# Shared-expert work, slot indices and combining placed elsewhere among the expert groups

**Profile.** The page is one execution under the profiler, slowest core; times in us unless marked ns, Lnnn a source line. Parts: engine busy times, 40 slices in busy tenths (PEclk is TensorE's granted clock), DMA queues, the critical chain, the costliest instruction groups (busy, mean ns, idle before and its releaser), DMA issues. The chain is left out here.

```text
span 2643.1 us, 96669 instructions
## 1 busy us (share of the span) xinstructions
PE 2301.5 (87%) x38362; PEld 1719.4 (65%) x38362; DVE 1664.2 (63%) x4410; ACT 1417.4 (54%) x3266; POOL 1168.1 (44%) x1478
## 2 busy tenths in 40 slices
PE   4969786699999999998999999899989999996696
PEld 2435464577777767777777777677777777775364
DVE  4673355476767667776777677676767766776512
ACT  1142213466656666665666666666656665664312
POOL 0002002455555556655565555555555655562100
PEclk9979898699999999999999999999999999997798
DMA  1054830000000000000000000000000000000100
GB/s 59 0 180 122 262 84 16 12 11 8 11 5 11 5 11 5 11 13 5 11 5 11 5 11 5 11 5 13 11 5 11 5 12 5 11 5 1 49 1 32
DMA packets 23886, 69.73 MB, mean 26 GB/s; under 512 B 6850, under 2 KB 16291, under 8 KB 19491
## 3 DMA queue, kind: packets, MB, share of 16 engines
q1 hardware_dynamic: 22690, 60.89, 7.6%
q0 software_dynamic: 768, 2.62, 0.3%
HBM read 58.78 MB, written 4.72 MB: 24 GB/s over the span
## 5 line engine op out<-in xcount | busy, mean ns | idle before, releaser
L1827 POOL TENSOR_TENSOR da_kqP<-da_kqP,da_dec 128x512 f32<-128x512 f32 x449 | 530.8, 1182 | 653.4 <-PE bank L1217 562.4
L1399 DVE SCALAR_TENSOR_TENSOR da_y<-bank,da_hc,da_y 128x511 f32<-128x511 f32 (+2 forms) x585 | 433.6, 741 | 12.0 <-ACT da_y L1621 5.0
L1172 PE MATMUL bank<-da_xs,da_w 128*128 128x512 f16 x1170 | 329.3, 393 | 0.0
L1448 DVE TENSOR_TENSOR da_AT<-bank,da_mask 128x128 f32<-128x128 f32 x385 | 112.1, 291 | 337.4 <-PE bank L1217 312.7
L1252 PE MATMUL bank<-da_MTs,da_Yf 64*64 64x32 f32 x6144 | 256.2, 222 | 75.5 <-ACT da_Yf L1674 61.1
L1830 POOL TENSOR_TENSOR da_kQ<-da_kQ,da_dec 128x256 f32<-128x256 f32 x449 | 306.5, 683 | 0.0
L1252 PEld LDWEIGHTS bank<-da_MTs,da_Yf 64*64 64x64 f32 x6144 | 221.2, 136 | 105.7 <-issue 95.9
L1674 ACT ACTIVATE da_Yf<-bank 128x128 f32<-128x128 f32 x384 | 107.8, 281 | 252.9 <-PE bank L1239 252.7
L1703 ACT ACTIVATE da_U<-bank 128x128 f32<-128x128 f32 x260 | 72.2, 278 | 293.1 <-PE bank L1279 289.6
L1239 PEld LDWEIGHTS bank<-da_M,da_AT 64*64 64x64 f32 x5120 | 177.7, 136 | 78.7 <-issue 55.6
L1239 PE MATMUL bank<-da_M,da_AT 64*64 64x32 f32 x5120 | 213.2, 224 | 0.0
(11 more groups left out here) (298 smaller groups left out, 4794.0 us busy)
## 6 DMA issues: line engine op xcount, KB each, us to landing
ex_wgu<-in_ex_wgu SPq DMA_DIRECT2D x16, 1408.0 KB
ex_wd<-in_ex_wd SPq DMA_DIRECT2D x16, 704.0 KB
da_w_raw<-in_da_w SPq DMA_DIRECT2D x17, 512.0 KB, 3.4
da_wo_raw<-in_da_wo SPq DMA_DIRECT2D x17, 128.0 KB, 2.2
x<-in_x SPq DMA_DIRECT2D x1, 2048.0 KB, 8.1
ex_tab<-ex_xh SPq DMA_DIRECT2D x1, 2048.0 KB, 10.3
ff_w_raw<-in_ff_w SPq DMA_DIRECT2D x1, 2048.0 KB, 9.3
out_x<-x SPq DMA_DIRECT2D x1, 2048.0 KB, 7.5
```

What stands on the lines that cost most here:

```text
L1172: mm = mmul(out, w[:, pw, r, :], src[:, px, c, b * L:(b + 1) * L], start=i == 0 and (s >= 3 or c == 0), stop=i == 2 and (s >= 3 or c == KC ...
L1399: v.scalar_tensor_tensor(out=y[:, s, k:L], in0=pj[s][:, 0:L - k], scalar=hc[:, s * TAPS + 3 - k:s * TAPS + 4 - k], in1=y[:, s, k:L], op0=A ...
L1827: g.tensor_tensor(r, r, f[:, :, 0].unsqueeze(1).unsqueeze(3).to_broadcast([P, 2, nb, w_]), ALU.mult).then_inc(scaled, 1)
```

**Starting point.**

| | before |
|---|---|
| time, median of three runs | 2655.03 us |
| profiled execution: its time / its span | 2645.11 us / 2643.1 us |
| TensorE matmul / weight load, busy | 2301.5 us (87%) / 1719.4 us (65%) |
| VectorE / ScalarE / GpSimd, busy | 1664.2 us (63%) / 1417.4 us (54%) / 1168.1 us (44%) |
| mean granted TensorE clock | 0.944 of full speed |
| TensorE busy, 210 to 220 us of the span | 10.00 of 10 us |
| TensorE busy, 277 to 310 us | 23.30 of 33 us, granted clock 0.86, DMA share 0.88 |
| TensorE busy, 343 to 369 us | 19.36 of 26 us, granted clock 0.87, DMA share 0.39 |

**Computes.**

```python
def _moe_infer(x, gate_w, w_gate, w_up, w_down):       # E, K, H, I = 64, 6, 256, 176; CAP = 32
    scores = jax.nn.softmax(x @ gate_w.T, axis=-1)
    topk_w, topk_i = jax.lax.top_k(scores, K)
    ...                                                # slot: position of a token in its expert's list
    valid = pos < CAP                                  # an expert takes its first 32 tokens
    buf = jnp.zeros((E, CAP + 1, H), x.dtype).at[flat_i, slot].set(x[token_ids])
    g = jnp.einsum('ech,ehi->eci', buf, w_gate)
    u = jnp.einsum('ech,ehi->eci', buf, w_up)
    y = jnp.einsum('eci,eih->ech', jax.nn.silu(g) * u, w_down)
    out_slots = y[flat_i, slot] * (flat_w * valid)[:, None]
    return out_slots.reshape(T, K, H).sum(axis=1)
y = _moe_infer(x, gate_w, w_gate, w_up, w_down)
shared = jax.nn.silu(hidden_states @ sw_gate) * (hidden_states @ sw_up) @ sw_down
return y + shared
```

**Change tried.** The slot indices are made directly behind the ranking, ahead of VectorE's remaining shared pieces. TensorE does pieces 3 to 6 and the down products of blocks 0 and 1 ahead of the groups; pieces 7 to 11 and the down products of blocks 2 and 3 stand inside groups 0 to 5. The combinings of groups 0 to 14 stand inside groups 6 to 15, by a table, one or two to a group. From piece 7 on the SiLU results go into the tile of the scores, once these are stored.

```diff
-        ssl = yf[:, :, :, :].rearrange("p q s d -> p q (s d)")
+        FIRST = 7
+        ssl = [yf[:, :, :, :].rearrange("p q s d -> p q (s d)"),
+               score[:, :, :].rearrange("p (q i) e -> p q (i e)", q=2)]
...
+        COMBINED = {6: (0, 1), 7: (2,), 8: (3, 4), 9: (5, 6), 10: (7,), 11: (8, 9), 12: (10,), 13: (11, 12),
+                    14: (13,), 15: (14,), 16: (15,)}
...
-            for g in range(1, B):
-                shared(3 * g)
-                shared_down(g - 1)
-                shared(3 * g + 1)
-                shared(3 * g + 2)
-                if g == 2:
-                    place()
-            shared_down(B - 1)
+            shared(3)
+            shared_down(0)
+            for n in range(4, 7):
+                shared(n)
+            place()
+            shared_down(1)
...
                 gate_up(g)
                 if g + 1 < G_:
                     turn_x(g + 1)
-                if g >= 1:
-                    combine(g - 1)
+                if g == 0:
+                    shared(7)
+                elif g == 1:
+                    shared(8)
+                elif g == 2:
+                    shared_down(2)
+                elif g == 3:
+                    shared(9)
+                    shared(10)
+                elif g == 4:
+                    shared(11)
+                elif g == 5:
+                    shared_down(3)
+                for k in COMBINED.get(g, ()):
+                    combine(k)
                 turn_h(g)
                 down(g)
-            combine(G_ - 1)
+            for k in COMBINED[G_]:
+                combine(k)
...
-            for n in range(6, 9):
-                shared(n)
             dve.wait_ge(placed, 1)
             v.tensor_scalar(idxf[:, :], bk[0][:, 0:G_], -1.0, float(T), ALU.mult, ALU.add).then_inc(indexed, 1)
             dve.wait_ge(indexed, 1)
             v.tensor_copy(idx[:, :], idxf[:, :]).then_inc(indexed, 1)
-            for n in range(9, len(pieces)):
-                shared(n)
+            shared(6)
...
-                hot_group(g)
+                if g < 2:
+                    shared(7 + g)
+                elif g == 3:
+                    shared(9)
+                    shared(10)
+                elif g == 4:
+                    shared(11)
+                for k in COMBINED.get(g + 1, ()):
+                    hot_group(k)
...
+                if n == FIRST:
+                    act.wait_ge(stored, 32)
```

More of the change, by code:

```diff
@@ L648, in shared @@
                     dve.wait_ge(sh_down, 4 * g)
-                v.tensor_tensor(hsh[0:k, c, :], ssl[0:k, n % 2, :], bk[7][0:k, :], ALU.mult).then_inc(sh_mul, 1)
+                v.tensor_tensor(hsh[0:k, c, :], ssl[n >= FIRST][0:k, n % 2, :], bk[7][0:k, :], ALU.mult).then_inc(sh_mul, 1)
             for s in range(2):
@@ L769, in shared @@
                     act.wait_ge(sh_mul, n - 1)
-                s_.activation(ssl[0:k, n % 2, :], bk[6][0:k, :], ACT.Silu).then_inc(sh_act, 1)
+                if n == FIRST:
+                    act.wait_ge(stored, 32)
+                s_.activation(ssl[n >= FIRST][0:k, n % 2, :], bk[6][0:k, :], ACT.Silu).then_inc(sh_act, 1)
             def keep_shared(g):
@@ L784, in _ @@
                               accum_out=esum[:, i:i + 1]).then_inc(exped, 1)
[L785 to L790, removed]
+            shared(3)
+            keep_shared(0)
+            for n in range(4, 7):
+                shared(n)
+            keep_shared(1)
             def keep_x(g):
@@ L813, in _ @@
                     keep_x(g + 1)
+                if g < 2:
+                    shared(7 + g)
+                elif g == 2:
+                    keep_shared(2)
+                elif g == 3:
+                    shared(9)
+                    shared(10)
+                elif g == 4:
+                    shared(11)
+                elif g == 5:
+                    keep_shared(3)
                 keep_h(g)
```

**Outcome.** The kernel now needs 1.0% less time.

The changed kernel takes 2631.70 us (median of four runs, 2620.32 to 2634.91) against 2656.11 us for the kernel before beside it; the ratio is 0.9898 with a 95% interval from 0.9869 to 0.9927. That is 24.4 us less. The profiled execution took 2634.51 us, its span is 2632.6 us and the mean granted TensorE clock 0.942.

The account below looks back on a forecast made before the run. It took the stretch from ranking to last expert group as bound by TensorE's order, then the weights; last down product near 342 instead of 367.5 us, 3 us off, leaves 22: 2655 - 22 = 2633 us, 8 in 10 between 2624 and 2644.

Parts of the forecast that it names:

- The main cause: Experts' groups: the weights stream starts early and runs under shared work; group 0's down product ends 25 us earlier.
- each group from 4 on waits for its weights: Experts' groups, kernel before: three buffers only, eleven loads in 102.4 us, 9.3 us each, group 13 starting at 346.9 us.
- The indices at about 206 us and group 0 at about 212 us: After the ranking: indices at about 206 us, groups behind block 1's shared down product at about 212 us, 28 us earlier.
- No gain from TensorE's order itself: Groups 0 to 5: five shared pieces and two down products, 28 us, move in, so the earlier start gains TensorE nothing.
- Group 0's down product at 219.5 us and group 13 at about 322 us: Experts' groups: group 0's down product ends near 219.5 us, 25 us earlier; eleven loads later group 13 can start.
- Three microseconds off: Early groups: gathers overlap load 3 and longer groups release buffers later; 3 us taken off, leaving a 22 us gain.
- About 20 us from group 13's start to the last down product: Last groups: two combinings in group 13, one each in the last two; last down product near 342 instead of 367.5 us.
- The way to a slower kernel: Groups 6 to 15: lower TensorE clock costs about 3 us more for each of ten, near 2660 us; slower: 0.04.

**Why the prediction was right.**

The prediction was 2633 us; the median is 2631.7 us. The main cause is the one it named. The weights of groups 3 to 15 come one after another through three buffers at 9.3 to 9.4 us a load, slower than the 5.93 us that TensorE needs for a group of the kernel before and the 7.6 us, on average, for one of the changed kernel (both with quarter loads, described next). The change has the first of these loads asked for 26.0 us earlier (218.4 instead of 244.4 us), so that the stream runs under shared-expert work that used to stand ahead of it. With only a quarter of each load from group 3 on (called quarter loads below), the kernel before took 2621.2 us and the changed kernel 2620.7 us: the 24.4 us between them are gone, although the changed kernel still started its groups 27.4 us earlier.

That the median lies 1.3 us from the forecast is luck: the interval of the ratio puts the gain between 19 and 35 us, and two terms of the sum missed in opposite directions, as the points show.

Point by point:

- In the kernel before each group from 4 on waits for its weights: groups 4 to 13 did, for 0.52 to 4.57 us, and groups 14 and 15 show no wait.
- The indices at about 206 us and group 0 at about 212 us: they came at 205.8 and 211.4 us.
- No gain from TensorE's order itself, since 28 us of shared work only move: with quarter loads the two kernels ended their last down product at 333.94 and 333.58 us.
- Group 0's down product at 219.5 us and group 13 at about 322 us: 218.4 and 321.96 us. The stream's pace was carried over from the kernel before (102.4 us for eleven loads) and held (103.6 us).
- Three microseconds off for gathers that overlap load 3 and for buffers released later: mis-sized. From the end of group 0's down product to group 13 it took 1.2 us more than before. Load 3 alone, under the gathers, was complete 13.2 us after its request instead of 10.7 us, by the trace's semaphore updates, which tell when a load has landed; the loads behind it made up about half of that.
- About 20 us from group 13's start to the last down product, counted as TensorE's own work: mis-sized the other way. It was 23.8 us, because two more loads had still to land. By the semaphore updates load 13 was complete at 321.87 us and load 15 at 339.77 us, 17.9 us later; group 15 started at 339.86 us, after a wait of 0.41 us, and took 5.9 us. Group 13 also ran slower, gate/up in 2.58 us instead of 1.37 us and its double combining in 6.81 us instead of 5.40 us, at the lower clock; but that did not set the end, as load 15 was asked for at 319.05 us, ahead of group 13, and group 15 waited for it all the same. The two misses nearly cancel: the forecast had the last down product near 342 us, 345 us with the 3 us taken off the gain, and it ended at 345.73 us.
- A little more came behind the groups: the last combining took 4.45 us at the lower clock before and 2.78 us now, so that the stage's closing norm was 22.9 us earlier where the last down product was 21.8 us earlier.
- The way to a slower kernel, all ten of the groups with combining at the lower clock, did not come about. In two of them, 11 and 13, gate/up took 2.6 us, both behind a wait of 2.7 to 3.0 us for weights.

The same gate/up product of the changed kernel takes 1.37 us or 2.58 us, the longer time behind a wait of 2.7 to 3.0 us, and the granted clock from 205 to 334 us was 0.95; with quarter loads, without such waits, it was 1.00 there in both kernels. The Trainium skill ("TensorE: Matmul & The Clock Gate", Part 1, The HAM clock gate) says that throttled is the default state and that activity releases it, with 1.2 and 2.4 GHz as the two levels. The trace agrees.

Some waiting for weights is left: with quarter loads the last down product of the changed kernel ended 12.2 us earlier (333.58 instead of 345.73 us).

What stays open: the next stage, with the same work in each, took 2015.8 to 2027.2 us in the four profiled executions of the kernel before and its variants and 2029.7 to 2032.0 us in the three of the changed kernel and its variants. No run here says why. A cost of some 9 us there, the difference of the two means, would have left a gain of about 14 us, and the timed gain is 24.4 us (19 to 35), so the times speak against it.

**What to carry to other kernels.**

When work waits for a stream of loads through a few buffers, look at when the first refill is asked for: here the release of the first buffer started the whole stream, and independent work is best placed behind that release and not ahead of it. To see whether a reordering helps the compute engine or the stream, shrink the loads in both kernels: a gain that vanishes with them was the stream's. Making an input ready earlier is worth nothing by itself while the engine that would use it has other work queued first: the slot indices 12.8 us earlier, as the only change to the kernel before, gave a ratio of 1.0015 (0.9998 to 1.0033).

**What the runs showed of the hardware.**

The pace of one and the same stream was not the same in all executions. In the kernel before with only the slot indices made earlier it was 9.1 us a load in one execution and 10.0 us in another, at like DMA shares (0.86 to 0.88) but 253 to 254 against 202 to 233 GB/s from 277 to 343 us. The two executions were on two chips, so which of chip and execution made the difference is not shown. Single traces of a kernel that is bound by such a stream can therefore lie 10 us or more apart (here the last down product ended at 365.73 and 377.88 us); the timed medians and the quarter loads carry the verdict, not the one pair of traces.

While the stream bound the groups the DMA share was 0.85 to 0.88 in the kernel before (277 to 343 us) and 0.91 in the changed kernel (277 to 310 us); it did not reach 1. In the semaphore updates of the kernel before, group 0's load of gate and up weights (128 rows) ends with 16 updates by DMA engines, from 158.1 to 160.0 us, and its load of down weights (88 rows) with 11, from 162.3 to 163.3 us. Of the 16 for group 5's gate and up weights five came at 264.3 to 264.7 us and the other eleven only at 266.2 to 267.0 us. The Trainium skill ("DMA: Bandwidth & Descriptors", Why a DMA increments its semaphore by 16 and not by 1, How many engines) says that a copy runs on the largest number of engines up to 16 that divides the slowest dimension of both its sides. For the 88 rows of the down weights that would be 11 engines, and the trace agrees with its 11 updates. An estimate from that page: these engines carry 1408/16 + 704/11 = 152 KB of a load and the other five 88 KB, and the mean over the busiest, 132/152, is 0.87, near the measured shares. That the uneven spread is what holds the stream at its pace is not shown, and spreading that load over 16 engines was not tried.
